# Eight-core gated cross block on Trainium2: butterflies for two more Hadamard groups, halves in the last tile, and new engine orders

## What was changed

Steps 4 and 5 take the two-block Hadamard product of tile 0 and then a butterfly. The part buffers are no longer written over by the rounded z, which has memory of its own. The maximum of tile 1 is taken in two halves of the columns, and so is its down product. x and ctx come in one input tensor. A first `pow` of GpSimd is run on a constant at the start. Work is dealt anew over the engines, and the written orders are new; TensorE's idle products (`keep_warm`) are 37 as before, but none stands behind the first attention products except one.

```diff
-CTX_RESTORED_BY = ("dve", "pool", "pool", "act")
-OUTPUT_BY = ("dve", "pool")
-LAST_BIT_BY = ("pool", "pool", "pool", "dve")
-Y_KEPT_BY = ("dve", "act", "act", "act")
+CTX_RESTORED_BY = ("pool", "dve", "pool", "pool")
+OUTPUT_BY = ("pool", "pool")
+LAST_BIT_BY = ("dve", "dve", "pool", "pool")
+Y_KEPT_BY = ("dve", "dve", "act", "act")
+CROSSED_BY = ("pool", "dve", "dve")
-SUMMED_BY = (("scalar", "vector", "scalar", "scalar", "scalar"),
-             ("vector", "scalar", "scalar", "vector", "scalar"),
+SUMMED_BY = (("scalar", "scalar", "vector", "vector", "scalar"),
+             ("scalar", "scalar", "scalar", "vector", "scalar"),
-ROUNDED_BY = (("gpsimd", "scalar", "scalar", "gpsimd"),
-              ("vector", "scalar", "gpsimd", "scalar", "vector", "vector", "scalar", "scalar"),
-              ("scalar", "gpsimd", "scalar", "gpsimd"))
+ROUNDED_BY = (("scalar", "gpsimd", "gpsimd", "gpsimd"),
+              ("vector", "scalar", "gpsimd", "scalar", "gpsimd", "vector", "scalar", "vector"),
+              ("gpsimd", "scalar", "scalar", "gpsimd"))
...
+        z_round = [blocks_of(raw[:, 1, 5120:5120 + FF]), blocks_of(ctx_sb[:, :])]
-        DOWN = tuple((t, 0, D) for t in range(T))
-        Z_ORDER = [GROUPS * t + g for t in range(T) for g in (0, 2, 1, 3)]
+        DOWN = ((0, 0, D), (1, 0, D // 2), (1, D // 2, D // 2))
+        Z_ORDER = [3, 2, 1, 0, 4, 6, 5, 7]
+        NARROW = 6
...
+            pool.memset(pow_warm[:, 0:1], 4.0).then_inc(powers_made, 1)
+            pool.wait_ge(powers_made, 2)
+            pool.tensor_tensor(pow_warm[:, 1:2], pow_warm[:, 0:1], minus_half[:, 0:1], ALU.pow)
...
             def second_maximum(t):
...
-                    dve.wait_ge(mag_done, GROUPS)
-                    dve.tensor_tensor_reduce(mag[:, 0:1024], mag[:, 0:1024], mag[:, 1024:2048], 1.0, 0.0, ALU.add, ALU.max,
-                                             accum_out=am2[:, t:t + 1]).then_inc(am2_done, 1)
+            def maximum_half(half):
+                low, high = slice(512 * half, 512 * (half + 1)), slice(1024 + 512 * half, 1536 + 512 * half)
+                dve.wait_ge(mag_done, GROUPS - 1 + half)
+                if half:
+                    dve.wait_ge(am2_done, 2)
+                dve.tensor_tensor_reduce(mag[:, low], mag[:, low], mag[:, high], 1.0, am2_low if half else 0.0, ALU.add, ALU.max,
+                                         accum_out=am2[:, 1:2] if half else am2_low).then_inc(am2_done, 1)
...
@@ vector, from the second tile's last steps @@
+            w_scale(2)
             low_part(5)
-            w_scale(2)
+            second_maximum(0)
             low_part(6)
-            second_maximum(0)
+            second_scale(0)
+            final_scale(0)
             times_up(7)
-            second_scale(0)
             pair(5, 0)
+            round_z(3)
             pair(5, 1)
             low_part(7)
-            round_z(2)
-            w_clamp(2, 0)
-            w_clamp(2, 1)
-            w_clamp(2, 2)
+            cross(5)
+            w_clamp(2, 3)
             pair(7, 0)
             pair(7, 1)
-            keep_zqT(1)
             last_bit(1, 0)
-            second_maximum(1)
+            maximum_half(0)
+            maximum_half(1)
             second_scale(1)
...
@@ tensor, transform(s) @@
-                if s < GROUPS:
+                if s < NARROW:
@@ tensor, the end @@
             transpose_z(4)
             transpose_z(6)
             down(1, 0)
+            down(2, 0)
             transpose_z(5)
+            down(2, 1)
             down(1, 1)
             transpose_z(7)
             down(1, 2)
+            down(2, 2)
             down(1, 3)
+            down(2, 3)
```

More of the change, by code:

```diff
@@ L108, in tiles, with blocks_of @@
             return ap.rearrange("p (t n) -> p t n", t=n)
+        def blocks_of(ap):
+            return ap.rearrange("p (g n) -> p g n", g=4)
         XW = T * D
@@ L237, in output_made, with part_wait @@
             return {"dve": x1_dve, "pool": x1_pool}[engine], OUTPUT_BY[:t + 1].count(engine)
-        def part_made(t, n):
-            return (cross_done, 2 * n) if t == 0 else (pair_done, GROUPS * t + n)
+        NARROW = 6
+        def part_wait(engine, t, n):
+            crossed = min(n, 2) if t else n
+            engine.wait_ge(cross_done, 2 * GROUPS * t + 2 * crossed)
+            if n > crossed:
+                engine.wait_ge(pair_done, GROUPS * t + n)
         def last_bits_wait(engine, t, n):
@@ L254, in last_bit_made, with rounded_to @@
             t, g = turn(n)
-            last_bits_wait(engine, t, 2 + 2 * (g % 2))
-        def over_part(n):
+            last_bits_wait(engine, t, (0, 2, 1, 3).index(g) + 1)
+        def rounded_to(n):
             t, g = turn(n)
-            return part[:, t, 512 * g:512 * (g + 1)]
+            return z_round[t][:, g, :]
         def rounded_z(n):
-            return over_part(n).bitcast(I16)[:, 0:512]
+            return rounded_to(n).bitcast(I16)[:, 0:512]
         def codes_z(n):
-            return over_part(n).bitcast(BF16)[:, 512:1024]
+            return rounded_to(n).bitcast(BF16)[:, 512:1024]
         def turned_z(n):
@@ L299, in read_out @@
             if kind == "down":
-                return final_done, 2 * (n + 1)
+                return final_done, (2, 3, 4)[n]
             return kept_y(n) if n % 2 == 0 else (pair_done, n + 1)
@@ L314, in _ @@
                     sp.dma_start(quarter(raw, m, k), w[k]).then_inc(w_loaded[m][k], 16)
-            for n, (t, first, size) in enumerate(DOWN):
+            for t in range(T):
                 for half in range(2):
-                    own = slice(first + size // 2 * half, first + size // 2 * (half + 1))
-                    sp.wait_ge(final_done, 2 * n + half + 1)
+                    own = slice(D // 2 * half, D // 2 * (half + 1))
+                    sp.wait_ge(final_done, 2 * t + half + 1)
                     sp.dma_start(out[:, t, own], x_sb[:, t, own]).then_inc(out_stored, 16)
-            sp.wait_ge(out_stored, 2 * 16 * len(DOWN))
+            sp.wait_ge(out_stored, 2 * 16 * T)
         @block.gpsimd
@@ L386, in cross @@
                 before = paired.rearrange("p (a b n) -> p a b n", a=2, b=2)
-                after = part[:, 0, 1024 * (s // 2):1024 * (s // 2 + 1)].rearrange("p (a b n) -> p a b n", a=2, b=2)
+                t, g = turn(s)
+                after = part[:, t, 1024 * (g // 2):1024 * (g // 2 + 1)].rearrange("p (a b n) -> p a b n", a=2, b=2)
                 pool.wait_ge(pair_done, s + 1)
@@ L405, in round_z @@
                 last_bit_made(pool, n)
-                pool.tensor_scalar(over_part(n), z[:, t, own], sq2[:, t:t + 1], ROUND, ALU.mult, ALU.add).then_inc(zr_pool, 1)
+                pool.tensor_scalar(rounded_to(n), z[:, t, own], sq2[:, t:t + 1], ROUND, ALU.mult, ALU.add).then_inc(zr_pool, 1)
             first_rsqrt(0)
+            signed(0, 5)
+            x_diagonal(0)
             first_rsqrt(1)
-            x_diagonal(0)
-            x_diagonal(1)
-            signed(0, 5)
             ctx_scaled(1)
             signed(5, 10)
+            ctx_dequantised(0)
             ctx_scaled(3)
-            ctx_dequantised(1)
+            x_diagonal(1)
             ctx_dequantised(2)
-            w_round(0, 0)
-            w_round(0, 3)
-            w_clamp(0, 0)
+            ctx_dequantised(3)
+            w_round(0, 1)
+            w_round(0, 2)
             second_rsqrt(0)
             second_rsqrt(1)
-            w_clamp(0, 1)
+            w_round(0, 3)
             w_clamp(0, 2)
-            first_output(1)
[L426 to L431, removed]
+            w_clamp(0, 3)
+            w_round(1, 2)
+            w_round(1, 4)
+            first_output(0)
+            w_clamp(1, 5)
+            w_clamp(1, 7)
+            w_clamp(1, 6)
+            cross(1)
+            last_bit(0, 1)
+            last_bit(0, 3)
+            w_round(2, 0)
+            w_clamp(2, 1)
+            first_output(1)
+            w_clamp(2, 0)
             w_round(2, 3)
-            w_clamp(2, 3)
+            w_clamp(2, 2)
         @block.scalar
@@ L548, in magnitude @@
                 own = slice(512 * first, 512 * (first + n))
-                act.wait_ge(*part_made(T - 1, first + n))
+                part_wait(act, T - 1, first + n)
                 act.activation(mag[:, own], part[:, T - 1, own], ACT.Abs).then_inc(mag_done, n)
@@ L558, in round_z @@
                 if t < T - 1:
-                    act.activation(over_part(n), z[:, t, own], ACT.Copy, scale=sq2[:, t:t + 1], bias=ROUND).then_inc(zr_act, 1)
+                    act.activation(rounded_to(n), z[:, t, own], ACT.Copy, scale=sq2[:, t:t + 1], bias=ROUND).then_inc(zr_act, 1)
                 else:
@@ L596, in _ @@
             ctx_step(2)
+            ctx_step(3)
+            gates_kept()
+            w_abs(0, 1)
             keep_xT(1)
+            w_abs(0, 4)
             w_abs(0, 0)
[L599 to L605, removed]
+            w_abs(1, 0)
             high_h2(0)
+            w_round(0, 0)
```

(113 more changed lines are left out.)

148 lines of the change are left out of this document (69 added, 79 removed).

## The program it belongs to

```python
x = x + tanh(g_xattn) * xattn(layernorm(x), ctx)      # fp8 codes per 1x128 block of x and 128x128 block of ctx
x = x + tanh(g_ffn)   * ffn(layernorm(x))

def h_bitlinear(x, w):
    xq = act_quant(fwht(x))        # Walsh-Hadamard transform, then 8-bit codes by each row's absolute maximum
    wq = weight_quant(w)           # round(w / mean|w|), clipped to -1, 0, 1, times mean|w|
    return einsum('bsh,oh->bso', xq, wq)

ffn(h) = h_bitlinear(silu(h_bitlinear(h, w_gate)) * h_bitlinear(h, w_up), w_down)   # 512 -> 2048 -> 512
```

## Baseline

| what | value |
|---|---|
| time, median of 3 (lowest to highest) | 94.46 us (94.44 to 94.62) |
| span of the profiled execution, slowest core | 88.8 us (cores 87.4 to 88.8) |
| granted TensorE clock, mean of die 0 / die 1 | 0.942 / 0.939 |
| busy: PE / VectorE / ScalarE / GpSimd | 73.6 / 70.9 / 70.0 / 36.6 us |
| chain that ended last: PE / ScalarE / VectorE / issue | 38% / 21% / 19% / 14% |

### One profiled run, no edit

The page is one execution under the profiler, slowest core; times in us unless marked ns, Lnnn a source line. Parts: engine busy times, 40 slices in busy tenths (PEclk is TensorE's granted clock), DMA queues, the critical chain, the costliest instruction groups (busy, mean ns, idle before and its releaser), DMA issues.

```text
span 88.8 us, 1268 instructions; the slowest of 8 cores (87.4 to 88.8 us)
## 1 busy us (share of the span) xinstructions
PE 73.6 (83%) x376; PEld 51.4 (58%) x376; DVE 70.9 (80%) x157; ACT 70.0 (79%) x116; POOL 36.6 (41%) x58
## 2 busy tenths in 40 slices
PE   4993079999996999979999999968899999726850
PEld 4993078998433568844447986424768885223310
DVE  1044898699964999899999899999999979975530
ACT  1796786867999999889999999986599998066600
POOL 1002699923800999998012000295199500000000
PEclk9999955557999999999999999999999999999999
DMA  0969999999999999999991000000000000000303
GB/s 8 306 147 303 322 329 310 306 321 340 362 343 336 310 314 366 369 303 340 351 299 74 7 0 0 0 0 0 0 0 0 0 0 0 0 4 7 114 4 118
DMA packets 3465, 14.89 MB, mean 168 GB/s; under 512 B 386, under 2 KB 1154, under 8 KB 1922
## 3 DMA queue, kind: packets, MB, share of 16 engines
q1 hardware_dynamic: 3312, 14.75, 51.0%
q10 hardware_dynamic: 146, 0.07, 0.3%
HBM read 14.29 MB, written 0.52 MB: 167 GB/s over the span
## 4 chain that ended last, share of the span: by engine, by line
PE 38%; ACT 21%; DVE 19%; issue 14%; DMA 3%; POOL 1%; DVEq 1%; POOLq 0%; ACTq 0%
ACT ternary L442 9%; PE bank L1235 8%; PE bank L1101 5%; PE bank L1137 4%; PE bank L1138 4%; PE bank L1119 4%; PE bank L1097 4%; DVE raw L860 4%; DMA x_sb<-x_dram 3%; DVE cols L957 3%; ACT stage L521 3%; ACT ternary L447 2%; PE bank L1145 2%; PE bank L1222 2%; ACT hi L528 2%
## 5 line engine op out<-in xcount | busy, mean ns | idle before, releaser
L442 ACT ACTIVATE ternary<-raw 128x2048 bf16<-128x2048 f32 (+1 forms) x12 | 18.8, 1579 | 0.0
L1097 PE MATMUL bank<-ones 128*128 128x128 f32 x74 | 14.9, 367 | 1.3 <-DVE cam L665 1.3
L1179 PE MATMUL bank<-ternary,xqT 128*128 128x512 bf16 x64 | 15.1, 380 | 0.0
L1097 PEld LDWEIGHTS bank<-ones 128*128 128x128 f32 x74 | 14.0, 278 | 1.9 <-DVE cam L665 1.3
L367 POOL TENSOR_SCALAR ternary<-raw,cols 128x2048 int16<-128x2048 f32 (+1 forms) x5 | 9.5, 1912 | 7.8 <-DVE cols L760 7.8
L447 ACT ACTIVATE ternary<-raw,cols 128x2048 int16<-128x2048 f32 (+1 forms) x8 | 12.3, 1573 | 0.3 <-DVE cols L760 0.3
L1137 PE MATMUL bank<-had_w,hi 128*128 128x256 f32 (+1 forms) x32 | 11.0, 363 | 0.0
L372 POOL TENSOR_SCALAR ternary<-ternary 128x2048 bf16<-128x2048 int16 (+1 forms) x5 | 8.9, 1787 | 4.0 <-ACT ternary L447 3.9
L1138 PE MATMUL bank<-had_w,lo 128*128 128x256 f32 (+1 forms) x32 | 10.2, 338 | 0.0
L1179 PEld LDWEIGHTS bank<-ternary,xqT 128*128 128x128 bf16 x64 | 5.8, 99 | 6.8 <-ACT stage L521 0.5
L398 POOL TENSOR_TENSOR raw<-raw 128x512 f32<-128x512 f32 x3 | 4.0, 1369 | 9.9 <-DVE raw L860 9.9
(11 more groups left out here) (122 smaller groups left out, 149.7 us busy)
## 6 DMA issues: line engine op xcount, KB each, us to landing
raw<-w_gate_dram SPq DMA_DIRECT2D x4, 1024.0 KB, 14.3
raw<-w_up_dram SPq DMA_DIRECT2D x4, 1024.0 KB, 23.9
raw<-w_down_dram SPq DMA_DIRECT2D x4, 1024.0 KB, 33.0
ctx_sb<-ctx_t_dram SPq DMA_DIRECT2D x4, 256.0 KB, 6.9
x_sb<-x_dram SPq DMA_DIRECT2D x2, 256.0 KB, 3.5
out_dram<-x_sb SPq DMA_DIRECT2D x4, 128.0 KB, 1.9
ident<-identity_dram ACTq DMA_DIRECT2D x1, 64.0 KB, 3.2
had<-hadamard_dram SPq DMA_DIRECT2D x1, 64.0 KB, 7.2
```

The source lines that it names most:

```text
L442: act.activation(share(ternary, m, i), share(raw, m, i), ACT.Abs, accum_out=wpart[:, SHARES * m + i:SHARES * m + i + 1]).then_inc(summed[" ...
L1097: pe.matmul(bank[7][:, 0:P], ones[:, :], ones[:, :], start=True, stop=True)
L1179: last = pe.matmul(dst[:, :], xqT[:, k, P * t:P * (t + 1)], ternary[:, m, at:at + D], start=(k == 0), stop=(k == KB - 1))
```

## Expected

From 62.5 to 77.2 us TensorE was taken to bound the kernel (busy 14.68 of 14.70 us), VectorE close behind. Gains of 0.9 + 0.8 + 0.6 + 0.4 = 2.7 us off 94.46 gave 91.8 us, range 89.9 to 94.2.

## Timing with the edit

New time over old: 1.027, so slower.

The changed kernel takes 97.73 us (median of 4, 96.64 to 98.44), the kernel before 94.45 us (median of 4, 94.13 to 94.62); the forecast was 91.8 us. The ratio of 1.027, with a 95% interval of 1.0236 to 1.0303, is that of the fast runs alone (97.25 and 96.64 us of the changed kernel), as in the two others two cores were granted only 0.85 to 0.86 of the clock. It is slower.

A forecast was written before the change was run, and what follows sets the result against it.

The forecast's parts named there:

- First term: Near the chain's start: a constant power run ahead removes GpSimd's first-use cost, up to 1.9 us, counted as 0.9 us.
- Second term: Steps 4 and 5: sixteen wide Hadamard products become narrow, 1.8 us less on TensorE, 0.8 us counted as VectorE gets a butterfly.
- Third and fourth terms: Kernel's end: tile 1's maximum in halves, 0.6 us less; one last output half under the other's products, 0.4 us less.
- The named way to slower: Behind attention, without idle products: clock 1.2 GHz, 24 gate and up products 5.5 us longer, ending at 97.3 us; slower 0.12.
- The base of the sum: Whole kernel: the 94.46 us of the kernel before, from which the forecast took its 2.7 us.

## Afterwards

### Why the prediction was wrong

The prediction was 91.8 us, by four gains of 2.7 us together and nothing for the new orders and dealing. Measured were 97.73 us. The main cause of the outcome is what was counted as nothing: the new orders and the work dealt to GpSimd. The scale of w_gate came at 31.7 us instead of 27.2, and the stretch from the scale of w_up to the first Hadamard product took another 2.6 us more.

- **"The new dealing moves some 4 us of work off ScalarE before step 4, and loads GpSimd, which waited there anyway; I add nothing for it."** This is the step that failed. GpSimd did wait in those stretches, but its results are needed by others in order. Its order put the second x diagonal behind the Hadamard matrices and two ctx steps, ready at 23.2 us instead of 12.9; moving this one step forward took the changed kernel from 97.73 to 95.31 us (from 94.1 to 92.6 us over the cores with a mean clock of 0.9 or more). With w_up's pieces rounded and clamped in the new way the up products waited for them, 1.28 and 0.55 us for VectorE's and 0.25 us for GpSimd's; with w_up's old dealing and order alone the kernel took 96.40 us (93.2 us over these cores). With the old first stage alone it took 98.16 us, as most cores fell to a clock near 0.81; the few at 0.9 or more had 92.3 us. With the old first stage and w_up's old dealing together it took 96.47 us, again with most cores near 0.81, and the few cores with a clock of 0.9 or more were 3.3 us faster than in the changed kernel. TensorE's own new order has a share: with nothing but the idle products moved in the kernel before, w_gate's scale came at 28.9 us instead of 27.2.
- **First term, 0.9 us for a power run ahead at the start.** Wrong: there was no first-use cost. The first power took 0.56 us before and 0.55 us after, 0.16 and 0.15 us behind its input. A 1.91 us piece called "issue" in the chain of waits was a wait for VectorE's second variance.
- **Second term, 0.8 us for the narrow Hadamard product.** Wrong in sign. Steps 4 to 7 took TensorE 9.4 us, as before the change: the time of the shorter products ended in waits. And the butterfly took 3.69 us instead of the 1.43 us counted, as GpSimd rounded and clamped w_down beside it; it delayed the magnitudes, through ScalarE's order also the last z block of tile 0, and then the down product. TensorE stood still for 2.48 us on every core, and on three of eight the clock fell to half behind it, where 16 down products took 5.30 us instead of 3.62. With the wide product put back alone the kernel took 95.54 us (92.6 against 94.1 us over the cores at 0.9 or more), without the standstill. VectorE had been named as the engine close behind, busy 13.89 of 14.70 us, but no slowing beside GpSimd was counted.
- **Third and fourth terms, 0.6 us for the maximum in halves and 0.4 us for the output in halves.** Both came as forecast. The maximum behind the last magnitude took 0.75 us instead of 1.23, 0.5 us less, and the last output ended 0.52 us behind the last product instead of 1.01, also 0.5 us less, on every core. The tail also got shorter in a way that was not forecast: from the first transpose of tile 1's codes to the last product it took 5.5 us instead of 6.5. The new code order, z's own memory and the split product may each have a share, as they were not tried apart.
- **The named way to slower, half clock behind attention for lack of idle products.** It came otherwise. The half clock, at 11 to 20 us in the kernel before, stood at 19 to 29 us, on the attention products (0.72 us each against 0.47 at full clock), and the gate and up products had 1.00 on six of eight cores; on the two others the clock was at half for some 3 us near 50 us. Fewer idle products behind attention raised the clock of the rest: with only these moved in the kernel before, no core of 32 was at 0.83 or less, where 106 of 160 had been.
- **The base of the sum.** The 94.46 us and the profiled span of 88.8 us belong to different clocks: the timed executions had most cores at 0.80 to 0.83 with spans near 92.1 us. The changed kernel keeps its cores above, and so shows 3.3 us of the 5.9 us that it is longer at like clock.

The granted 0.81 is neither 2.4 nor 1.2 GHz and no mean of the two, but a level of its own of about 1.95 GHz. With the old first stage put back, core 5 was profiled at it, in every stretch from 28 to 94 us, as in this one (columns as for the stretches above):

```profile
50.00:60.00 10.00, 9.85 (x61) 7.63 (x60) 8.72 (x16) 7.47 (x11) 4.28 (x6) 0.81 0.01 2
```

The Trainium skill, page "TensorE: Matmul & The Clock Gate", section "Seeing it yourself", names a peak-current limiter that grants 13/16 of the clock once three cores of a die run dense products. The level of 0.81 and its going away when 15 idle products leave the stretch behind the turning of x agree with it. The same section of the Trainium skill says that a whole die is taken to that level; here pairs of cores were, with others of the same die at 0.94, and the measurement decides. That no other cause acts was not shown.

What stays open is how much of the 97.73 us would be left with the repairs of the first stage, of w_up and of the Hadamard product in one kernel, which was not run, and how much of the first stage's loss is GpSimd's order and how much the half clock on attention, since moving the one step removed both on the core shown.

### What to carry to other kernels

An engine that stands idle is not free: before giving it a step, ask which step of another engine needs the result and what the new order puts in front of it, and whether the engine that receives the step slows its neighbour. A butterfly in place of a product pays only where the vector engine has room after its own slowdown beside GpSimd is counted. Before adding gains to a measured time, check that the profiled execution and the timed ones ran at the same granted clock.

### What the runs showed of the hardware

- Four VectorE additions of 128x256 took 1.43 us with GpSimd idle and 3.69 us beside two GpSimd instructions of 2.1 us: the first two of them 0.99 and 2.10 us, each ending 0.3 us after one of GpSimd's.
- The granted clock has a third level, 0.81, held from 28 to 94 us in a profiled core. Of 160 core executions of the kernel before 106 had a mean of 0.80 to 0.83, and it came by pairs of cores. In one run cores 2 and 3 had 0.807 and 0.830 and all six others 0.94; spans were 92.1 and 90.9 against 87.5 to 89.1 us.
- Moving idle products alone, with no other instruction changed, took this level away in all 32 core executions.
- A standstill of TensorE of 2.5 us in the second half was followed by half clock on 3, 6 and 7 of 8 cores in the profiles of three kernels.
- A power of GpSimd took 0.56 us as the first of the kernel and 0.55 us with another run ahead of it.
- Three other kernels with the new placing of idle products had 3 of 144 core executions at 0.83 or less; the two with the old placing had 62 of 80.
